# One pass of gate, up and down per gathered tile, with the results added to the residual rows by a scatter, in an attention and mixture-of-experts layer

**Profile.** How to read it: one execution, slowest core, us unless ns; L and a number is a source line. 1 busy time by engine, 2 the same in 40 slices (tenths; PEclk the granted TensorE clock), 3 DMA queues, 4 the chain that set the end, 5 groups by cost and what they waited for, 6 DMA issues and landing times.

```text
span 1060.7 us, 19156 instructions; the slowest of 8 cores (1036.9 to 1060.7 us)
## 1 busy us (share of the span) xinstructions
PE 821.1 (77%) x5708; PEld 446.1 (42%) x5783; DVE 479.6 (45%) x968; ACT 365.6 (34%) x602; POOL 270.3 (25%) x403
## 2 busy tenths in 40 slices
PE   0993698699799858854989988699999875996670
PEld 0551454355455535532544443355545432342220
DVE  2220654667477455662564345222323212437654
ACT  0241435256555524660521221022222212323323
POOL 4010222423322323351210010222222000016754
PEclk9997799699999868976999999899999987999975
DMA  9998477889799868969427147879893999888995
GB/s 159 162 167 144 85 165 146 180 158 179 159 166 182 168 132 175 209 157 183 138 61 158 57 148 260 284 157 134 146 146 107 254 232 329 309 286 262 332 322 210
DMA packets 82067, 196.44 MB, mean 185 GB/s; under 512 B 13556, under 2 KB 27508, under 8 KB 81716
## 3 DMA queue, kind: packets, MB, share of 16 engines
q0 software_dynamic: 31424, 71.31, 40.2%
q1 hardware_dynamic: 50548, 123.91, 38.2%
HBM read 174.14 MB, written 87.38 MB: 247 GB/s over the span
## 4 chain that ended last, share of the span: by engine, by line
PE 46%; DMA 29%; DVE 8%; issue 8%; POOL 4%; ACT 3%; DVEq 0%; SPq 0%; POOLq 0%; ACTq 0%
PE ps L1014 14%; PE ps L676 6%; DMA scdram<-sw 6%; DMA XT<-ydram,slots 5%; DMA ydram<-yb 5%; DMA xg<-xbdram,toki 4%; PE ps L687 4%; PE ps L881 4%; PE ps L873 4%; PE ps L699 4%; DMA ktdram<-kt 3%; ACT sw L1692 2%; DMA WK<-Wk 2%; DMA SU<-Su 2%; DMA rkb<-ktdram 2%
## 5 line engine op out<-in xcount | busy, mean ns | idle before, releaser
L1014 PE MATMUL ps<-wall,xgT 128*128 x605 | 139.1, 383 | 2.2 <-issue 1.3
L1014 PEld LDWEIGHTS ps<-wall,xgT 128*128 128x128 bf16 x624 | 60.1, 99 | 67.3 <-issue 4.5
L1100 PE MATMUL ps<-SD,hs 128*128 128x512 bf16 x251 | 65.5, 420 | 26.2 <-DVE xs L1589 15.5
L1692 ACT COPY sw<-ps 112x512 f32<-112x512 f32 (+1 forms) x76 | 76.8, 1118 | 15.1 <-PE ps L775 10.0
L873 PE MATMUL ps<-XT,SG 128*128 128x512 bf16 x245 | 62.2, 397 | 25.5 <-DMA SU<-Su 19.5
L676 PE MATMUL ps<-XT,WQ 128*128 128x448 bf16 (+1 forms) x320 | 68.3, 364 | 17.2 <-DMA WK<-Wk 17.2
L1561 DVE TENSOR_TENSOR hb<-sil,ps 128x512 bf16<-128x512 f32 x39 | 26.8, 687 | 117.5 <-ACT sil L1815 117.5
L1014 PE MATMUL ps<-wall,XT 128*128 x258 | 63.4, 401 | 20.7 <-DVE yb L1574 18.0
L687 PE MATMUL ps<-WV,XT 128*128 128x512 bf16 x286 | 72.8, 401 | 6.6 <-ACT kr L1683 4.1
L676 PE MATMUL ps<-XT,WK 128*128 128x464 bf16 (+1 forms) x320 | 74.1, 381 | 1.0 <-issue 1.0
L2057 POOL DMA_INDIRECT xg<-xbdram,toki x39 | 37.5, 961 | 137.8 <-PE ps L995 112.2
(11 more groups left out here) (247 smaller groups left out, 1533.7 us busy)
## 6 DMA issues: line engine op xcount, KB each, us to landing
ydram<-yb SPq DMA_DIRECT2D x39, 512.0 KB, 3.8
scdram<-sw SPq DMA_DIRECT2D x36, 448.0 KB, 10.2
wall<-wgbdram SPq DMA_DIRECT2D x7, 2048.0 KB, 16.0
xr<-x SPq DMA_DIRECT2D x16, 512.0 KB, 8.2
x1dram<-xr SPq DMA_DIRECT2D x16, 512.0 KB, 6.5
wide<-awdram SPq DMA_DIRECT2D x18, 448.0 KB, 5.0
wgbdram<-Wg POOLq DMA_DIRECT2D x7, 1024.0 KB, 17.7
wgbdram<-Wu POOLq DMA_DIRECT2D x7, 1024.0 KB, 17.2
```

What stands on the lines that cost most here:

```text
L1014: ins = pe.matmul(out, lhsT, w.bitcast(BF16), start=first, stop=last)
L1100: ins = pe.matmul(b[z][:], hs[:, TOK * c + 128 * m: TOK * c + 128 * m + 128], SD[:, 1024 * c + 512 * z: 1024 * c + 512 * z + 512], start=c ...
L1692: ins = a.copy(view(sw[w], 4 * h, [[1, 4], [8, 128]], n), view(pS[h], 0, [[128, 4], [1, 128]], n))
```

**Timings so far.**

- time, median of 3 runs: 1057.15 us (1054.69 to 1058.07)
- profiled execution: 1062.23 us, span of its slowest core 1060.7 us
- granted TensorE clock, the two dies: 0.910 and 0.912
- TensorE matmul busy: 821.1 us, 77% of the span
- VectorE, ScalarE, GpSimd busy: 479.6, 365.6, 270.3 us
- moved by DMA: 196.44 MB, mean 185 GB/s
- chain of waits that ended last: TensorE 46%, DMA 29%, VectorE 8%, issue 8%

**Task.**

```python
x = _layernorm(x + attn(x, ...))
logits = xf @ Wr + expert_bias
top_v, top_i = jax.lax.top_k(logits, K)              # K = 2 of E = 8
probs = jax.nn.softmax(top_v, axis=-1)
rw = jnp.zeros_like(logits).at[jnp.arange(T)[:, None], top_i].set(probs)
gate = jnp.einsum('td,edf->tef', xf, Wg)             # d = 1024, f = 512
up = jnp.einsum('td,edf->tef', xf, Wu)
h = jax.nn.silu(gate) * up
eo = jnp.einsum('tef,efd->ted', h, Wd)
out = jnp.einsum('te,ted->td', rw, eo)
out = out + jax.nn.silu(xf @ Sg) * (xf @ Su) @ Sd    # shared, 1024 wide
x = _layernorm(x + out)
```

**Patch.** Gate, up and down of a gathered tile now run in one pass: TensorE does gate of tile t-1, turns the hidden rows of tile t-2, does up of t-1 and down of t-2. The scaled rows of a tile (128 x 1024 float32, 4 KB each) are added by one accumulating indirect DMA of GpSimd to the rows of `x1dram`; unused slots of a tile point at 128 rows of padding behind it. A scatter waits for the one before it. `ydram` and its gathers are gone, and the last loop reads `x1dram` after the last scatter. All expert weights now have a place in SBUF at the same time, which moves most buffers; the casts of the down weights to bfloat16 go from the gate stage to the attention; the store of the key table is issued ahead of the band's waits; the shared gate and up weights are waited for in quarters; the last shared products use a second pair of PSUM banks. The diff, cut to its core:

```diff
+LOW = 1216
+BASE = 57152
+GPOS = [147264, 89920, 106304, 122688, 180032, 1216, 17600, 57152]
+DPOS = [163648, 171840, 139072, 196416, 204608, 81728, 73536, 147264]
+HSPOS, SDPOS, XPOS, SQPOS, STPOS = 89920, 155456, 122688, 180032, 196416
+PAD = 128
...
-    x1_dram = nc.dram_tensor("x1dram", [TOK, E], F32, kind="Internal").ap()
+    x1_dram = nc.dram_tensor("x1dram", [TOK + PAD, E], F32, kind="Internal").ap()
...
+        toki = sb("toki", [128, ET], U32, se)
+        toks = sb("toks", [128, ET], U32, se)
+        probs = sb("probs", [128, ET], F32, se)
+        etab = sb("etab", [1, 2 * ET], I32, se)
+        assert used[0] <= LOW
+        pad_to(LOW + 32768, se)
+        sg = sb("sg", [128, 512], F32, se)
+        hTt = sb("hTt", [128, 512], BF16, se)
+        hb = sb("hb", [128, 512], BF16, se)
+        yr = [sb(f"yr{j}", [128, 1024], F32, se) for j in range(2)]
+        pad_to(46912, se)
+        xgT1 = sb("xgT1", [128, 1024], BF16, se)
+        xgT = [sb("xgT0", [128, 1024], BF16, se), xgT1]
+        xg = [sb(f"xg{j}", [128, 1024], BF16, se) for j in range(3)]
...
+            sp.dma_start(out=bass.AP(x1_dram.tensor, TOK * E, [[E, PAD], [1, E]]),
+                         in_=wide[0][:].bitcast(F32)).then_inc(m_zero, 16)
...
+                if s and s % 4 == 0 and s <= 20:
+                    u = s // 4 - 1
+                    sp.wait_ge(g_kt, u + 1)
+                    nj = 4 if u < 4 else 3
+                    sp.dma_start(out=bass.AP(kt_dram[u].tensor, 0,
+                                             [[32, 116], [116 * 32, nj], [1, 32]]),
+                                 in_=view(kt[u % 2], 0, [[32, nj], [1, 32]], 116)
+                                 ).then_inc(m_kt[u % 2], 16)
                 if i4 is not None:
                     n = nq(i4)
                     if i4 >= 2:
 
                         sp.wait_ge(v_sm, i4 - 1)
-                    if i4 % 4:
-                        load_table(i4)
+                    if i4 % 4 == 0:
+                        sp.wait_ge(m_kt[(i4 // 4) % 2], 16 * (i4 // 8 + 1))
+                    load_table(i4)
...
-                if s and s % 4 == 0 and s <= 20:
-                    u = s // 4 - 1
-                    sp.wait_ge(g_kt, u + 1)
-                    nj = 4 if u < 4 else 3
-                    sp.dma_start(out=bass.AP(kt_dram[u].tensor, 0,
-                                             [[32, 116], [116 * 32, nj], [1, 32]]),
-                                 in_=view(kt[u % 2], 0, [[32, nj], [1, 32]], 116)
-                                 ).then_inc(m_kt[u % 2], 16)
-                if i4 is not None and i4 % 4 == 0:
-                    sp.wait_ge(m_kt[(i4 // 4) % 2], 16 * (i4 // 8 + 1))
-                    load_table(i4)
...
+            load_gate_up(3)
             attention_left(sp)
-            for e in (2, 3, 4):
-                load_copy(e)
-            for k in range(NFILL, 32):
+            load_down(2)
+            for k in range(NFILL, 29):
                 store_hidden(k)
-                if k == NFILL + TAB:
-
-                    sp.wait_ge(p_rank, 3)
-                    load_copy(5)
+
+            sp.wait_ge(p_shu, 28)
+            load_gate_up(4)
+            store_hidden(29)
+            sp.wait_ge(p_rank, 3)
+            load_down(5)
+            store_hidden(30)
+            load_down(6)
+            store_hidden(31)
+
             sp.wait_ge(p_shu, 32)
-            for e in (6, 7):
-                load_copy(e)
-            sp.wait_ge(m_pred, 16 * 7)
-
-            for e in range(4):
-                sp.wait_ge(p_gu, 32 + e)
-                for d in (2 * e + 1, 2 * e + 2):
-                    if d < NEXP:
-                        at = DPOS[d] // 2
-                        sp.dma_start(out=wall[:, at:at + 4096],
-                                     in_=wdb_dram[d - 1],
-                                     max_dma_last_dim=ROWB).then_inc(
-                                         m_wd if d < 4 else m_wd4, 16)
-            sp.wait_ge(p_gu, ET)
+            load_down(3)
+            load_gate_up(5)
+            load_down(4)
+            load_gate_up(6)
+            sp.wait_ge(v_tab, 3)
+            sp.wait_ge(v_route, 1)
+            load_gate_up(7)
+
+            sp.wait_ge(p_gu, 16)
+            load_down(7)
...
+            for tb in range(4):
+                sp.wait_ge(p_gu, 34 + tb)
+                load_hidden(tb)
...
-            for t in range(ET):
-                if t in (8, 12, 16):
-                    load_x1((t - 8) // 4)
-                if t == 4:
-                    sp.dma_start(out=hs[:], in_=hs_dram,
-                                 max_dma_last_dim=ROWB).then_inc(m_hl, 16)
-                sp.wait_ge(a_y, t + 1)
-                sp.wait_ge(v_y, t + 1)
-                sp.dma_start(out=bass.AP(y_dram.tensor, 128 * t * E,
-                                         [[E, 128], [1, E]]),
-                             in_=yb[t % 3][:]).then_inc(m_y[t % 3], 16)
             sp.wait_ge(p_dn, ET)
-            for m in range(3, 6):
+            sp.wait_ge(m_ya, 16 * ET)
+            for m in range(6):
                 load_x1(m)
...
+                ahead = k >= NFILL and k % 2 == 0
+                g, u = pP if ahead else (pST, pA)
+                at = 8192 * (f // 4) + 1024 * (f % 4)
+                if k < 8 and f % 2 == 0:
+                    pe.wait_ge(m_wqk[f // 2], 64)
...
+            def gate(t):
+                if t < 7:
                     pe.wait_ge(m_e[t], 32)
+                elif t == 16:
+                    pe.wait_ge(m_e[7], 32)
                 pe.wait_ge(v_xg, t + 1)
                 if t == 0:
-                    pe.wait_ge(a_P, NP)
-                    pe.wait_ge(v_route, 2)
+                    pe.wait_ge(a_shs, 31)
+                    pe.wait_ge(v_shh, 31)
+                    pe.wait_ge(v_route, 1)
                 elif t == 1:
-                    pe.wait_ge(v_route, 3)
+                    pe.wait_ge(v_tab, 2)
                 else:
                     pe.wait_ge(v_h, t - 1)
-                off = load_offset(f"gate{t}", etab[0:1, t:t + 1], 8192,
-                                  8192 + 7 * 16384)
-                for z, bank in enumerate((g, u)):
-                    for c in range(8):
-                        ins = at_offset(off, 8 * z + c, bank[:],
-                                        xgT[t % 2][:, 128 * c:128 * c + 128],
-                                        c == 0, c == 7)
+                off = load_offset(f"gate{t}", etab[0:1, t:t + 1], 0,
+                                  max(GPOS) - LOW)
+                for c in range(8):
+                    ins = at_offset(off, c, pairs[t % 2][0][:],
+                                    xgT[t % 2][:, 128 * c:128 * c + 128],
+                                    c == 0, c == 7)
+                ins.then_inc(p_gate, 1)
+                return off
...
+            def up(t, off):
+                for c in range(8):
+                    ins = at_offset(off, 8 + c, pairs[t % 2][1][:],
+                                    xgT[t % 2][:, 128 * c:128 * c + 128],
+                                    c == 0, c == 7)
                 ins.then_inc(p_gu, 1)
...
+            def down(t):
+                if t < 7:
+                    pe.wait_ge(m_d[t], 16)
+                elif t == 16:
+                    pe.wait_ge(m_d[7], 16)
+                pe.wait_ge(a_hT, t + 1)
+                if t:
+                    pe.wait_ge(a_y, t)
+                    pe.wait_ge(v_y, t)
+                else:
+                    pe.wait_ge(v_shh, 32)
+                off = load_offset(f"down{t}", etab[0:1, ET + t:ET + t + 1], 0,
+                                  max(DPOS) - LOW)
+                for c in range(4):
+                    for z in range(2):
+                        ins = at_offset(off, 2 * c + z, dpair[z][:],
+                                        hTt[:, 128 * c:128 * c + 128],
+                                        c == 0, c == 3)
+                ins.then_inc(p_dn, 1)
+                pe.free_register(off.val)
 
             for t in range(ET + 2):
                 if t < ET:
                     rows_turn(t)
                 if 1 <= t <= ET:
-                    gate_up(t - 1)
+                    off = gate(t - 1)
                 if t >= 2:
                     hidden_turn(t - 2)
-
-            def down(t):
-                b = pairs[(t + 2) % 3]
-                if t == 0:
-                    pe.wait_ge(v_route, 4)
-                    pe.wait_ge(v_shh, 32)
-
-                if t == 0:
-                    pe.wait_ge(m_wd0, 16)
-                elif t == 1:
-                    pe.wait_ge(m_wd, 48)
-                elif t == 4:
-                    pe.wait_ge(m_wd4, 64)
-                pe.wait_ge(a_hT, t + 1)
-                if t >= 3:
-                    pe.wait_ge(a_y, t - 2)
-                    pe.wait_ge(v_y, t - 2)
-                elif t:
-                    pe.wait_ge(v_h, ET)
```

(229 more changed lines are left out.)

276 lines of the change are left out of this document (143 added, 133 removed).

**Effect.** Change in run time: +1.5%.

The changed kernel takes 1.5% longer: ratio to the kernel before 1.0151, 95% interval 1.0100 to 1.0203 (1068.6 to 1084.2 us; the kernel before 1054.7 to 1058.2 us). The median over all its runs, 1079.1 us, includes two in which one die ran at a lower clock; all ratios in this document leave such runs out, the medians in us do not.

What follows compares the result with a forecast made beforehand. The prediction took the serial scatter, at 7.5 us a tile, to bound the merged pass. From 1057 us, plus 24 for the pass, minus 42 for the last stage and 18 for the attention: about 1020 us, range 958 to 1095.

Steps and rivals of the forecast that it cites:

- The pace of the merged pass: Gate, up and down in one pass: serial scatters of an estimated 7.5 us each set the pace, 293 us, 24 more.
- less company: Merged pass: the scatter also reads what it adds to, but shares with less than the 512 KB gather of 8.2 us.
- TensorE's floor: Merged pass if TensorE sets the pace: 4.18 us now plus 1.7 for down, 5.9 us a tile, 230 us.
- the 958 us: Kernel time forecast if a tile of the merged pass takes 5.9 us; also the low end of the range.
- The last stage: Shared down product: loses 32 gathers of 512 KB, keeps 16 loads and 16 stores; 75 instead of 117 us, 42 less.
- The forecast floor: Last stage: TensorE's 65 us and some 10 of start and end, 75 us.
- The attention: Early key table and shared weights in quarters: 18 us back of TensorE's 28.9 and 19.5 us waits; earlier casts may eat some.
- The early key table: Attention: key table stored and loaded ahead of the band's waits; part of the 18 us expected back, not sized alone.
- The waits for the shared weights in quarters: Attention: waiting for the shared weights by quarters; part of the 18 us expected back, not sized alone.
- strongest way to the other side: Merged pass: accumulating scatter takes 10 us, pass 390 us, kernel about 1118 us; slower in all was given 0.25.

**Why the prediction was wrong.**

**The measured cause.** The kernel became 1.5% slower because each accumulating scatter of 512 KB has to wait for the one before it, and one step of that chain takes longer than TensorE's work on a tile: 8.28 us in the mean on the slowest core and 7.4 in the median, against the 6.3 to 6.5 us that a tile takes where TensorE sets the pace. With the same scatters split into two independent chains, the results of every second tile going to a copy that is never read, the landing time in the middle of the pass stayed (6.5 and 6.6 us), the mean step on the eight cores fell from 8.22 to 6.68 us, and the ratio to the kernel before from 1.015 to 0.976. With the addition left out of the scatter, still in one chain, landing fell from 6.5 to 3.4 us and the ratio to 0.953.

**The pace of the merged pass: the mechanism right, the size wrong.** The prediction said that the scatter, not TensorE, would set the pace, and sized it at 7.5 us for each of 39 tiles, 293 us. This is the term that turned a forecast of 3.5% faster into 1.5% slower. From the first expert matmul to the last landing the pass took 341.3 us, 49 more than that. Of these, 30 are the mean step, 8.28 instead of 7.5 us: the estimate fits the usual step (median 7.43 us), but seven scatters, which by the order of issue ran beside loads of expert weights or of hidden rows, took 7.7 to 16.8 us, 32.8 us above 6.5 each. With the hidden rows loaded after the last scatter, the three slow ones near the end were gone and the stretch from first to last scatter was 14 us shorter in the mean. The prediction had said that the scatter would have "less company" than the gather it was sized by, and that was the mistake: the gathers of rows, 9 MB of expert weights, the shared down weights and 4 MB of hidden rows all fell into the pass. That the median step came out so near 7.5 us is in part luck: the 7.5 us were meant for issue to landing, which took 6.7 us in the median, and the 0.8 us between one landing and the next issue weren't in the sum.

**The fill at the start: left out.** The other 19 us lie between the first expert matmul (663.7 us) and the first scatter (683.1 us): the pipeline has to fill, and the copy for the second tile waited for a store of shared hidden rows that stood behind weight loads in the queue. With these stores put first this stretch was 11.4 us on the slowest core, yet the kernel wasn't faster (ratio 1.018): the first four scatters took 48.3 instead of 39.6 us there.

**TensorE's floor: somewhat too low.** 5.9 us a tile was two stretches of matmuls and turns added up. TensorE is indeed busy 6.0 us a tile, but the pauses between come on top: 6.54 us a tile with the addition left out, 6.3 in the middle of the pass with two chains. With the addition left out the pass took 263 to 266 us from the first expert matmul to the last landing, on the five cores that show it, not 230. So the 958 us that the prediction gave for this case was out of reach too: 0.906 of the kernel before, where 0.953 was measured.

**The last stage: right in kind, and better than forecast.** 32 gathers of 512 KB went, and the stage took 63.9 us instead of 117.7; the prediction had 42 us of gain, it was 53.8. The forecast floor was TensorE's busy time of before, 65 us, but that had been at a mean clock of 0.81; after the change the stage ran at 0.85 with 47.6 us busy on the records kept, and part of the products was done before the last scatter landed.

**The attention: near in sum, by luck.** The prediction expected 18 us back out of TensorE's waits. The first expert matmul came 14 us earlier on the slowest core and 9 in the mean of the cores, but hardly through these waits: from 60 us to the last shared product TensorE was idle for 112.6 us before and 111.1 after, in the mean. The early key table did its part: put back behind the band's waits, TensorE's waits on `att`, the attention's result, grew from 13.2 to 22.6 us and the first expert matmul came 10 to 15 us later, though the kernel's time grew by 4 to 5 us only, with intervals that overlap. But the wait in the first unit took as much, growing from 16.8 to 30.5 us, which putting the table back didn't undo; its cause stays open. The waits for the shared weights in quarters gave 2 us (18.6 to 16.4), since the last two quarters were also issued a step or two later; issued together they took 12.3 us. More than half of the 9 us came from a place that the prediction didn't name: from the last shared product to the first expert matmul it was 9.6 us before, when TensorE waited there for the first gathered rows (7.9 us on the slowest core), and 4.1 us after. The tokens are now ranked two shared products earlier, so the gathers can start sooner; no run put that back.

**The sum.** On the slowest cores, the forecast difference was -36 us. The pass adds 52 to it (49 in its length, and 3.7 because the stretch that it replaced was 265.3 and not 269 us), the last stage takes 12 off, the attention adds 4: +8 us, the difference of the two spans, 1068.9 and 1060.7 us. The "strongest way to the other side" had a pass of 390 us at 10 us a scatter; the turn to slower needed far less, a mean step of 8.3 us and a fill of 19 us.

**One scatter against its bytes.** The Trainium skill, page "DMA: Bandwidth & Descriptors", section "Anatomy of one DMA — SWDGE (gpsimd) path", fits a DMA issued by GpSimd as 2.0 us plus its bytes at 436 GB/s; for 512 KB that gives an estimate of 3.2 us. The traces agree for the plain scatter, which landed after 3.4 us in the median, and not for the accumulating one, which on the slowest core landed after 6.0 us at the least and 6.5 in the median. The Trainium skill, same page, section "Rules for kernel authors", says that an accumulating DMA reads its destination and writes it later, so that another write in between is lost, and that one must wait for the earlier one's semaphore. That is the wait which costs here; no run shows the loss itself, since none let two scatters into one tensor overlap.

**What to carry to other kernels.**

A serial chain of transfers sets the pace by issue, landing and the engine's start together, and by its mean (8.28 us here), not its median (7.43): measure or bound one link, then count what else will move beside it, since each slow link is lost for good. Accumulating into DRAM trades a later gather (54 us saved here) for such a chain; it pays only if a link is shorter than the compute between two, or if two chains with separate targets can alternate. What it would cost to add the second target back at the end wasn't measured here. A wait that moves off the path (the store of hidden rows) gives nothing as long as the same bytes then slow the chain.

**What the runs showed of the hardware.**

- The addition nearly doubles the time to landing of a scatter of 128 rows of 4 KB: 6.5 us in the median from 750 to 900 us with it, 3.4 us without.
- It costs DMA time beyond the bytes that are counted. Between 733 and 883 us a step of the changed kernel is 7.65 us in the mean (20 scatters issued from 733.7 to 879.1 us) at a DMA share of 0.69 and 123 GB/s, so the engines are busy 5.3 us and move 0.94 MB a tile; with a plain scatter the step is 6.54 us at 0.47 and 142 GB/s, so 3.1 us busy for 0.93 MB.
- GpSimd is busy longer for an accumulating indirect DMA of 128 rows of 4 KB than for a plain one, 1.59 against 0.98 us.
- A scatter beside bulk loads can take 2.6 times as long (16.8 against 6.5 us). What two accumulating scatters cost each other isn't shown: in the middle of the pass with two chains they landed after 6.6 us with a step of 6.3, so they hardly overlapped, and where they overlapped more (12.2 to 15.7 us each at the start) weights were being loaded beside them.
